# Four-layer cross-attention network: layers 0 and 1 run layer by layer over all batches in one program, two batches side by side

## The diff under test

The four blocks and the initial one become a single block with one barrier at its end. Layer 0 is done for all batches first, then layer 1. Both loops have five turns `(b, a)`: (none, 0), (0, 1), (1, 2), (2, 3), (3, none). In layer 0, a turn does the MLP of batch b and the cross attention of batch a, with the lists of PE, ACT and DVE interleaved as shown; the context projections of the next batch n, those for layer 1 included, are made in the same turn, and the expanded keys and values for layer 1 go to DRAM and come back later. In layer 1, a turn does for batch b everything behind its self attention (output projection, norm, cross attention, gated MLP) and for batch a everything up to and with its self attention. x has two buffers; it is stored after layer 0 and loaded again for layer 1. The weights are split into more transfers, all issued at the start except those of the gated MLP, which take the place of layer 0's weights. The copies of `v1` out of PSUM move from DVE to ACT. The norm helpers are split into `pe_mean`, `pe_var`, `act_squares`, `act_rstd`, `dve_centre` and `dve_scale`, with the same instructions; layer 3 now calls these instead of its own copies.

```diff
+            region = sb("region", [P, W0N])
...
+            slots = sb("slots", [P, 5, 8, T])
+            slot_a, slot_b, slot_c, slot_d, slot_e = (slots[:, i, :, :] for i in range(5))
+            kv = sb("kv", [P, 2, 8, P])
+            xs = sb("x", [P, 2, ND, T])
+            late_ln = sb("late_ln", [P, ND, T])
+            sm8, ri8 = sb("sm8", [P, 8, 8]), sb("ri8", [P, 8, 8])
...
+            q1, q2, hid, k1 = slot_a, slot_b, slot_c, slot_d
+            v1 = slot_e.rearrange("p (t a) c -> p t (a c)", t=NT)
+            kbd1, vbd1 = kv[:, 0, :, :], kv[:, 1, :, :]
+            early = (st.dx, st.sq, st.rs, st.ln)
+            late = (slot_c[:, 0:2, :], slot_c[:, 2:4, :], slot_c[:, 4, :], late_ln)
+            turns = [(None, 0), *((b, b + 1) for b in range(B - 1)), (B - 1, None)]
...
                 def _(sp):
                     sp.dma_start(cst[:, :], cst_in).then_inc(const_loaded, 16)
+                    for b in range(B):
+                        sp.dma_start(cxs[:, b, :, :], ctx_in[b].rearrange("p (k t) -> p k t", k=2)).then_inc(ctx_loaded, 16)
+                    sp.dma_start(region[:, 0:W0["w1"]], w0_in[:, 0:W0["w1"]]).then_inc(w0a_loaded, 16)
                     sp.dma_start(v0[:, :], v0_in).then_inc(const_loaded, 16)
-                    sp.dma_start(w0[:, :], w0_in).then_inc(w0_loaded, 16)
...
-            end_of_block()
-
-
-            nc.gpsimd.wait_ge(w0_loaded, 16)
-            nc.gpsimd.dma_start(w1a[:, :], w1a_in).then_inc(w1a_loaded, 16)
-            nc.gpsimd.dma_start(w1b[:, :], w1b_in).then_inc(w1b_loaded, 16)
-
-            for b in range(B):
-                pr = st.count_anew()
-                with nc.Block() as block:
...
+                    sp.dma_start(x_of(0), x_in[0].rearrange("p (k t) -> p k t", k=ND)).then_inc(x_here[0], 16)
+                    sp.dma_start(wkv2, w1b_in[:, W1B["k"]:W1B["o"]]).then_inc(kv_weights, 16)
+                    sp.dma_start(x_of(1), x_in[1].rearrange("p (k t) -> p k t", k=ND)).then_inc(x_here[1], 16)
+                    sp.dma_start(region[:, W0["w1"]:W0N], w0_in[:, W0["w1"]:W0N]).then_inc(w0b_loaded, 16)
+                    sp.dma_start(w1a[:, :], w1a_in).then_inc(w1a_loaded, 16)
+                    sp.dma_start(wq2[:, :], w1b_in[:, 0:W1B["k"]]).then_inc(w1b_loaded, 16)
+                    sp.dma_start(wo2[:, :], w1b_in[:, W1B["o"]:W1B["p"]]).then_inc(w1b_loaded, 16)
...
+                    for b, a in turns:
+                        if a == 0:
+                            sp.wait_ge(act_done, pr.act.at("pre2 out"))
+                            for i in range(B):
+                                sp.dma_start(rows(i)[:, :, 0:KEYS], p2[:, :, i * KEYS:(i + 1) * KEYS]).then_inc(pre_stored, 16)
+                            keep_context(0)
+                        if b is not None:
+                            sp.wait_ge(dve_done, pr.dve.at(f"{b} l0 down 1 out"))
+                            sp.dma_start(rows(b)[:, :, KEYS:S2], x_of(b)).then_inc(x_stored, 16)
+                            sp.wait_ge(x_stored, 16 * (b + 1))
+                            source = x_in[b + 2].rearrange("p (k t) -> p k t", k=ND) if b + 2 < B else rows(b - 2)[:, :, KEYS:S2]
+                            sp.dma_start(x_of(b), source).then_inc(x_here[b % 2], 16)
+                        if a is not None and a + 1 < B:
+                            keep_context(a + 1)
+                    sp.wait_ge(pe_done, pr.pe.at(f"{B - 1} l0 down 1"))
+                    sp.dma_start(region[:, 0:W1BN - W1B["p"]], w1b_in[:, W1B["p"]:W1BN]).then_inc(ff_loaded, 16)
...
+                    def scores0(a, u):
+                        qt, g = units0[u]
+                        bk, freed = st.scr.take(f"{a} x0 s {u}", pr.dve, f"{a} x0 shifted {u}")
+                        if freed:
+                            pe.wait_ge(*freed)
+                        nc.tensor.matmul(bk, q0(a)[:, g, qt * P:(qt + 1) * P], kbd0(a)[:, g, :], start=True, stop=True)\
+                            .then_inc(pe_done, pr.pe.step(f"{a} x0 s {u}"))
+
+                    before()
+                    context(0)
+                    before2()
+                    query0(0)
+                    for b, a in turns:
+                        n = a + 1 if a is not None and a + 1 < B else None
+                        if a is not None:
+                            pe.wait_ge(dve_done, pr.dve.at(f"{a} q0 1 out"))
+                            pe.wait_ge(dve_done, pr.dve.at(f"{a} kbd0"))
+                        if b is not None:
+                            pe.wait_ge(w0b_loaded, 16)
+                            pe.wait_ge(dve_done, pr.dve.at(f"{b} n0 out"))
+                        for j in range(8):
+                            if b is not None:
+                                st.pe_linear(pe, f"{b} l0 up", w0("w1", 2, FF), lns[b % 2], ND, [j], pr.act)
+                            if a is not None:
+                                scores0(a, j)
+                        if b is None:
+                            keys2(0)
+                            values2(0, 0)
+                            values2(0, 1)
+                        if a is None:
+                            st.pe_mean(pe, "0 n1", x_of(0), (x_here[0], x_count(1, 0)))
+                        if b is not None:
+                            pe.wait_ge(act_done, pr.act.at(f"{b} l0 up 7 out"))
+                            st.pe_linear(pe, f"{b} l0 down", w0("w2", 8, D), wide0[b % 2], 8, [0], pr.dve)
+                        if a is None:
+                            st.pe_var(pe, "0 n1", early)
+                        if b is not None:
+                            bk, freed = st.lin.take(f"{b} l0 down 1", pr.dve, f"{b} l0 down 1 out")
+                            if freed:
+                                pe.wait_ge(*freed)
+                        for k in range(8):
+                            if b is not None:
+                                mm = nc.tensor.matmul(bk, w0("w2", 8, D)[:, k, P:2 * P], wide0[b % 2][:, k, :],
+                                                      start=k == 0, stop=k == 7)
+                            if a is not None and k < 7:
+                                flip0(a, k)
+                        if b is not None:
+                            mm.then_inc(pe_done, pr.pe.step(f"{b} l0 down 1"))
+                        if a is not None:
+                            flip0(a, 7)
+                        if n is not None:
+                            query0(n)
+                        if a is not None:
+                            pe.wait_ge(act_done, pr.act.at(f"{a} x0 flipped 7"))
+                            for g in range(2):
+                                product(f"{a} x0 o {g}", pr.dve, f"{a} x0 o {g} out",
+                                        [(slice(0, T), vbd0(a)[:, g, hp, :], pt0(a)[:, g, hp, :], hp == 0, hp == 3)
+                                         for hp in range(4)])
+                        if n is not None:
+                            context(n)
+                        if a is not None:
+                            pe.wait_ge(dve_done, pr.dve.at(f"{a} x0 o 1 out"))
+                            st.pe_linear(pe, f"{a} o0", w0("o", 2, D), q0(a), 2, range(2), pr.act)
+                        if n is not None:
+                            keys2(n)
+                        if a is not None:
+                            st.pe_mean(pe, f"{a} n0", a0(a), (act_done, pr.act.at(f"{a} o0 1 out")))
+                        if n is not None:
+                            values2(n, 0)
+                        if a is not None:
+                            st.pe_var(pe, f"{a} n0", norm0(a))
+                        if n is not None:
+                            values2(n, 1)
...
+                    for b, a in turns:
+                        if b is not None:
+                            pe.wait_ge(dve_done, pr.dve.at(f"{b} s1 o 7 out"))
+                            st.pe_linear(pe, f"{b} o1", mat(w1a, W1A["o"], 8, D), q1, 8, range(2), pr.dve)
+                        if a:
+                            st.pe_mean(pe, f"{a} n1", x_of(a), (x_here[a % 2], x_count(1, a)))
+                        if b is not None:
+                            st.pe_mean(pe, f"{b} n2", x_of(b), (dve_done, pr.dve.at(f"{b} o1 1 out")))
+                        if a:
+                            st.pe_var(pe, f"{a} n1", early)
+                        if b is not None:
+                            st.pe_var(pe, f"{b} n2", late)
+                        if a is not None:
+                            pe.wait_ge(w1a_loaded, 16)
+                            pe.wait_ge(dve_done, pr.dve.at(f"{a} n1 out"))
+                            st.pe_linear(pe, f"{a} q1", mat(w1a, W1A["q"], 2, INNER), st.ln, 2, range(8), pr.act)
+
+                        def keys(u):
+                            if a is not None and u < 8:
+                                st.pe_linear(pe, f"{a} k1", mat(w1a, W1A["k"], 2, INNER), st.ln, 2, [u], pr.act)
```

(215 more changed lines are left out.)

588 lines of the change are left out of this document (246 added, 342 removed).

## The computation

```python
def layer0(x, xf):                       # 16 heads of 16; 64 keys from the context
    out = attention(x @ Wq + bq, xf @ Wk + bk, xf @ Wv + bv) @ Wo + bo
    h = layer_norm(out) * ln_g + ln_b
    out = out + gelu(h @ W1 + b1) @ W2 + b2          # 256 -> 1024 -> 256
    return x + out

def layer1(x, context):                  # 16 heads of 64
    x = attn(ln(x, g1, b1), ln(x, g1, b1), Wq1, Wk1, Wv1, Wo1, bo1) + x    # self: 512 keys
    x = attn(ln(x, g2, b2), context, Wq2, Wk2, Wv2, Wo2, bo2) + x          # cross: 64 keys
    a, gate = split(ln(x, g3, b3) @ Wp + bp)                               # 256 -> 2 x 1024
    return a * gelu(gate) @ Wf + bf + x
```

## The kernel as it stood

| | before |
|---|---|
| median of 3 runs | 4731.24 us (4728.09 to 4732.82) |
| profiled execution, its time | 4731.41 us |
| profiled execution, its span | 4729.6 us |
| instructions | 51833 |
| PE busy | 3834.0 us (81%) |
| DVE busy | 3081.8 us (65%) |
| ACT busy | 2356.9 us (50%) |
| POOL busy | 2118.6 us (45%) |
| granted PE clock, mean | 0.944 of full speed |

### Its profile

One profiled execution on the slowest core, in us unless ns is written; L12 is line 12 of the kernel. 1 busy time (PEld: TensorE's weight loads), 2 busy tenths in 40 slices (PEclk: granted clock), 3 DMA queues, 4 the chain that ended last, 5 costly groups with the idle time before them and its releaser, 6 DMA issues. The chain is left out here.

```text
span 4729.6 us, 51833 instructions
## 1 busy us (share of the span) xinstructions
PE 3834.0 (81%) x16584; PEld 1973.5 (42%) x16584; DVE 3081.8 (65%) x4208; ACT 2356.9 (50%) x4461; POOL 2118.6 (45%) x2146
## 2 busy tenths in 40 slices
PE   6987898798789757887788878887788867877787
PEld 3443343344344324444444444444444434334343
DVE  2543263264235338999899998999899966464543
ACT  2321331232223147777677767777677635354352
POOL 0210020021002037888778877788777843132231
PEclk9998999899899979999999999999999989999998
DMA  3000000000000042322323333322323210000000
GB/s 137 1 1 11 0 1 5 7 1 1 11 0 1 5 130 84 90 76 74 88 81 84 90 95 85 90 74 76 88 81 83 70 73 2 11 1 11 1 5 5
DMA packets 132060, 215.92 MB, mean 46 GB/s; under 512 B 18960, under 2 KB 118544, under 8 KB 124496
## 3 DMA queue, kind: packets, MB, share of 16 engines
q1 hardware_dynamic: 131504, 201.08, 14.9%
q0 software_dynamic: 288, 11.53, 0.6%
HBM read 186.26 MB, written 26.30 MB: 45 GB/s over the span
## 5 line engine op out<-in xcount | busy, mean ns | idle before, releaser
L1758 POOL TENSOR_TENSOR m_db<-m_u,m_bb 128x512 f32<-128x512 f32 (+1 forms) x1280 | 1466.5, 1166 | 454.9 <-DVE m_hh L1710 452.2
L1710 DVE TENSOR_TENSOR_SCAN m_hh<-psum,m_kept,m_db 128x512 f32<-128x512 f32 (+1 forms) x1024 | 1194.8, 1200 | 30.3 <-POOL m_u L1803 17.5
L1509 ACT ACTIVATE psum<-m_dt,m_am 128x512 f32<-128x512 f32 (+1 forms) x1280 | 818.5, 644 | 414.5 <-DVE m_hh L1710 411.2
L1437 PE MATMUL psum<-cst,m_hh 128*128 128x128 f32 x4608 | 661.7, 284 | 333.0 <-DVE m_yt L1724 220.2
L1437 PEld LDWEIGHTS psum<-cst,m_hh 128*128 128x128 f32 x4608 | 521.9, 144 | 767.9 <-DVE m_yt L1724 433.1
L1447 PE MATMUL psum<-m_ys,cst 128*128 128x512 f32 x1024 | 544.6, 614 | 0.0
L797 POOL TENSOR_SCALAR a_pr<-a_pr,a_ri 128x512 f32<-128x512 f32 x256 | 174.5, 695 | 681.4 <-DVE a_ri L614 681.4
L1724 DVE SCALAR_TENSOR_TENSOR m_yt<-psum,m_bc,m_yt 128x512 f32<-128x512 f32 x600 | 436.2, 727 | 53.6 <-PE psum L1437 52.6
L1521 ACT ACTIVATE m_ys<-psum,m_bc 128x512 f32<-128x512 f32 x512 | 344.2, 672 | 26.7 <-PE psum L1437 25.8
L797 POOL TENSOR_SCALAR c_pr<-c_pr,c_ri 128x512 f32<-128x512 f32 x256 | 174.4, 695 | 407.1 <-DVE c_ri L733 403.1
L534 POOL TENSOR_TENSOR a_pr<-a_pr,a_ri 128x512 f32<-128x512 f32 x64 | 66.6, 1042 | 627.0 <-DVE a_ri L502 627.0
(11 more groups left out here) (222 smaller groups left out, 5809.6 us busy)
## 6 DMA issues: line engine op xcount, KB each, us to landing
m_bb<-b_rows SPq DMA_DIRECT2D x48, 1024.0 KB, 4.7
m_xr<-x_line SPq DMA_DIRECT2D x128, 192.0 KB, 3.8
m_bb<-b_rows SPq DMA_DIRECT2D x32, 768.0 KB, 4.3
m_xr<-x_line SPq DMA_DIRECT2D x128, 160.0 KB, 3.3
m_xr<-x_line SPq DMA_DIRECT2D x128, 128.0 KB, 3.1
m_xr<-x_line SPq DMA_DIRECT2D x128, 96.0 KB, 3.2
a_w1b<-w1b_in POOLq DMA_DIRECT2D x1, 7168.0 KB, 29.1
x_line<-m_xc SPq DMA_DIRECT2D x32, 192.0 KB, 4.6
```

Of the source, the lines that this page charges most:

```text
L1437: mm = nc.tensor.transpose(s[:, e * P:(e + 1) * P], hh[:, n % 2, e, t * P:(t + 1) * P], ident)
L1509: nc.scalar.activation(bank(DECAY[u % len(DECAY)])[:, 0:w], dt[:, g % 2, e, 0:w], ACT.Exp, scale=am[:, layer_of(g) % 2, e * DS + n:e * DS ...
L1710: nc.vector.tensor_tensor_scan(hh[:, n % 2, e, 0:w], bank(DECAY[u % len(DECAY)])[:, 0:w], db[:, u % 4, 0:w], kept[:, n, e:e + 1] if g % NI ...
L1758: nc.gpsimd.tensor_tensor(db[:, u % 4, 0:w], us[:, g % 2, e, 0:w], bb[:, at % 2, n % 4, 0:w], ALU.mult).then_inc(pool_done, pr.pool.step(f ...
```

## Timing with the edit

The kernel now needs 4.3% less time.

| | before | after |
|---|---|---|
| median of 4 runs | 4732.03 us (4728.09 to 4734.33) | 4527.17 us (4522.28 to 4531.63) |
| profiled execution, span | 4729.6 us | 4520.2 us |
| first phase, to the end of its last product | 1645.8 us | 1440.9 us |
| PE busy in the first phase | 1379.4 us | 1311.9 us |
| granted PE clock in the first phase | 0.94 | 0.98 |

The change takes 205 us off: the ratio of the times is 0.957, 95% interval 0.9556 to 0.9584. All of it lies in the first phase, which ends 1645.8 - 1440.9 = 204.9 us earlier; the rest of the program has 4729.6 - 1645.8 = 3083.8 us before and 4520.2 - 1440.9 = 3079.3 us after. In the phase PE is busy for 1379.4 - 1311.9 = 67.5 us less and idle for 204.9 - 67.5 = 137.4 us less.

What follows compares the result with a forecast made beforehand. PE was taken to set the time, losing part to latency. Layer 0's 322 us plus layer 1's 1171 make 1493 against 1644 before, about 150 gained, less 3 for unforeseen waits: 4584 us, between 4550 and 4625.

Steps and rivals of the forecast that it cites:

- PE sets the time: Of one batch's 409.50 us PE is busy 344.87 and idle 64.6, lost in stretches of dependent work that another batch's multiplications fill.
- Layer 0, 322 us with the load: Layer 0's five turns: a full one 75 us (attention 35, MLP 28, context products 7, waits 5), first 80, fourth 60, last 32.
- Layer 1, 1171 us: Layer 1's turns: three full ones of 289 us (self attention 112, other PE work 155, idle 8, norms and tails 14), first 161, last 143.
- Self attention stays as it is: Self attention, 120.00 us with PE busy for 111.71, was forecast to stay unchanged.
- The clock is part of it: Mean granted clock before: 0.82 in layer 0's opening and cross attention, 0.88 in layer 1's; layer 0's attention about 35 us at full clock.
- The strongest way to the other side: In-order ACT and DVE lists make turns last as their parts in sequence; refetching x and context adds 10 us: about 4741; slower 0.03.

## Afterwards

### Why the prediction missed

Main cause of the measured outcome: the multiplications of one batch stand in the latency gaps of another. With both layers put back to one batch after the other, in the same single program with the same early transfers, the kernel took 4658.3 us, so 131 of the 205 us go. Layer 1 alone put back took 4614.6 us (87 us), layer 0 alone 4562.5 us (35 us). The remaining 68 to 74 us are what the single program keeps: 27 us of them are three waits of 9.1 us for the next batch's transfer, and 2.7 us an earlier start; the rest is not isolated.

The forecast was 4584 us, a gain of 147 us, where 205 us were measured. Point by point:

- *PE sets the time, and its idle time sits in the norms, the cross attentions and the block edges.* Right. PE is idle for 137 us less in the phase, and a full turn of layer 1 loses 10.3 us at the first norms, 11.1 at the cross attention and 5.9 at the third norm when its two batches are done one after the other.
- *Layer 0, 322 us with the load: 80 + 75 + 75 + 60 + 32.* It ends at 329.8 us. The turns took 66 (with the start 77), 77, 78, 62 and 36 us. In a full turn PE is busy for 67.4 us, where 70 were forecast, and idle for 9.2, where 5 were, because it waits 6.9 us (6.7 in the next) for x: x has two buffers, and the store of one batch and the load of the next into its place lie in the way. The prediction did not have this wait.
- *Layer 1, 1171 us: a first turn of 161, three full turns of 289, a last one of 143.* This is the step that failed; it took 1440.9 - 329.8 = 1111.1 us, as 150.9, three times 270.7 and 148. A full turn was summed up as 112 us of self attention and 155 us of other PE work, which is 267 us, plus 8 us of idle time inside self attention and 14 us of norms and tails. Measured were 254.7 us of PE work (100.5 and 154.2), 8.3 us and 7.7 us. So the PE work was put 12 us too high and the waits that stay 6 us, three times over. The first turn was put 10 us too high: it is priced about like the same stretch of one batch before, 163 us, but its norm now runs beside the last turn of layer 0. Against that, layer 0 was put 8 us too low and the last turn 5.
- *Self attention stays as it is.* Right for self attention itself: from its first product to the output projection it takes 108.8 us with 100.5 us of PE work in both kernels. The 112 us for it were read from a window cut at round times, 979 to 1099 us, which holds 12.7 us of the output projection (o1) as well. The stretch read as layer 1's cross attention, 43.3 us of PE work in 59 us, likewise holds a projection of 14.0 us and the third norm.
- *The clock is part of it.* It was in the sum as 42.5 to 35 us for layer 0's attention. For layer 1 the 267 us of PE work are close to what this work takes before, at a granted clock of 0.96: 273.0 us of PE time less 7.3 us of context products that moved, 265.7 us. In the kernel after, the clock of a full turn is 1.00 and the work takes 254.7 us; gate and up, for one, go from 29.4 to 27.6 us, the output products of the cross attention from 10.5 to 7.7. Over the phase the granted clock goes from 0.94 to 0.98, and 67.5 us of PE busy time go with nearly the same instructions (5136 to 5088). Some 30 of them are gone in the single program alone (1349.6 us with both layers put back). How much of the clock reaches the end was tested for layer 1: with its batches one after the other and PE multiplying constants in the waits, the kernel took 4598.8 us instead of 4614.6. So some 16 of layer 1's 87 us are clock, after what the added multiplications delay, and the larger part is filled time.
- *The strongest way to the other side, turns as long as their parts one after the other.* It did not come: a full turn of layer 1 takes 270.7 us where its parts in sequence take 303.8, and even that sequence is faster than the kernel before.

How the 267 us came to be too high stays open between two ways, as the forecast does not say what its 155 us of other PE work are made of. Either they are the time of the kernel before, taken over at its lower clock: its layer 1 outside the window from 979 to 1099 us has 273.0 - 7.3 - 111.7 = 154.0 us, with hardly any of the projection in them. Or they were priced at the full clock with the projection among them, like the 154.2 us measured after; then the projection, 14.0 us, was counted twice. Both come to nearly the same sum, and the size of the miss does not tell them apart. The windows of the kernel before, layer 1 and its self attention (length, then busy time of PE, PEld, DVE, ACT and POOL, and the granted clock third from the end):

```profile
923.20:1240.00 316.80, 273.00 (x1105) 135.10 (x1104) 136.32 (x220) 87.28 (x192) 51.95 (x72) 0.96 0.01 3
977.47:1086.28 108.81, 100.52 (x640) 53.84 (x640) 82.93 (x136) 46.23 (x128) 43.62 (x64) 1.00 0.00 1
```

And those of a full turn in the kernel after, all other work and then self attention:

```profile
480.75:642.64 161.89, 154.20 (x425) 71.74 (x425) 43.88 (x71) 42.84 (x70) 8.32 (x8) 1.00 0.02 7
642.64:751.41 108.77, 100.52 (x641) 53.77 (x641) 83.73 (x137) 46.17 (x128) 43.46 (x64) 1.00 0.03 11
```

The timeline of PE where self attention ends and the output projection begins, before and after:

```profile
1083.54 1.95 PE L581 MATMUL psum<-a_norm,a_big 128*64 128x256 f32 x16 [0.94 <-DVE a_norm L637]
1086.28 14.00 PE L337 MATMUL psum<-a_big,a_w1a 128*128 128x512 f32 x32 [0.79 <-DVE a_big L620]
```

```profile
748.67 1.95 PE L578 MATMUL psum<-a_slots 128*64 128x256 f32 x16 [0.94 <-DVE a_slots L634]
751.41 14.00 PE L334 MATMUL psum<-a_slots,a_w1a 128*128 128x512 f32 x32 [0.80 <-DVE a_slots L617]
```

In both, one wait of 0.8 us for DVE parts self attention from the projection. A window cut at such a wait, and not at a round time, holds one stage.

The Trainium skill says in "Perfetto Trace Analysis", Optimization Strategy, that a kernel whose most-contended engine changes over time may gain from interleaving those regimes. No run here tests that condition: PE is the busiest engine in every window above, and what the interleaving filled, for 131 us of 4732, are waits of this one engine.

### What to carry to other kernels

Where a chain of small dependent steps over several engines leaves PE idle, put another batch's independent multiplications of about the length of each gap into PE's list at that place, and into the lists of the engines that copy them out, in the same order. Sum up a new schedule from stretches that are cut at the waits between stages, so that none holds part of the next stage, and price its multiplications by rows at the clock that the new schedule will have: here the same work of layer 1 took 265.7 us of PE time at a clock of 0.96 and 254.7 us at 1.00. When two batches share two buffers, look for the store and load that come between the last use and the next one; that wait is new, and the old profile does not show it (here 6.9 us).

### What the runs showed of the hardware

The same 32 PE instructions (queries of layer 1's cross attention) take 13.97 us, at a granted clock of 1.00, when PE multiplied in the gap of 3.8 us before them, and 15.67 us, at 0.89, when it was idle there; the 16 behind the cross attention take 7.61 or 9.51 us. The granted clock has two levels, 1.2 and 2.4 GHz, and these figures are means over a stretch: it is 1.00 of full speed over a full turn with the change, 0.97 with the batches one after the other, and 0.93 in the last turn, which has nothing to fill it. Multiplications whose results nobody reads paid here: they took 14 to 16 us off, although a turn's cross attention and self attention took 1.9 us longer with them.

The Trainium skill says in "TensorE: Matmul & The Clock Gate", Loop structure matters more than you think, that the loop nest decides whether multiplications run at the higher clock, and that they should stay back to back while other engines and transfers work. The trace agrees, by the 13.97 and 15.67 us above.

A store of x (128 x 2 x 512 float32, 0.5 MB) and the load into the same place, each waited for, took 6.4 us from the issue of the first to the first multiplication that uses the second. The first multiplication waited until 10.71 us with the change and until 12.15 us with both layers put back, both times for a small table of vectors (`a_v`) that was queued behind the first 1.5 MB of the weights. These weights, which the same multiplication reads, landed only about 0.2 us before the table (7.4 us after their issue at 3.06 us, and 8.9 us after that at 3.07), so the order of the two matters little.
